# The causal mask of an attention layer: from TensorE products to a GpSimd select and a fused VectorE pass

## The edit

The mask products go. For the row maximum, VectorE adds a row mask and takes the maximum in one instruction for each head, after a small memset as a fence. For the transposed scores, GpSimd sets the exponentials above the diagonal to zero, and the value products wait for that. The ternary preparation becomes part of GpSimd's list of selects.

```diff
+BELOW_AT = (("scoreT", 1, 0), ("scoreT", 2, 0), ("scoreT", 4, 0))
...
+            def split_ternary(k):
+                pool.wait_ge(abs_summed, k + 1)
+                pool.partition_all_reduce(abstot[:, k:k + 1], abssum[:, k:k + 1], P, ...)
...
+                pool.tensor_scalar(below[:, k % 2], stage[:, (UP + k) % 2], tnhalf[:, k:k + 1], 1.0,
+                                   ALU.is_lt, ALU.mult).then_inc(below_done, 1)
...
+            def cut(b, first):
+                for event in ORDER:
+                    kind, p, u = event
+                    if kind != "scoreT":
+                        continue
+                    n = TJ * p + u
+                    if first and event in BELOW_AT:
+                        split_ternary(BELOW_AT.index(event))
+                    pool.wait_ge(exp_done, b * 32 + n + 1)
+                    at = slice(n % PT_SLOTS, n % PT_SLOTS + 1)
+                    pool.tensor_tensor(cut_fence[:, at], epsc[:, 0:1], epsc[:, 0:1], ALU.add)
+                    block = pt[:, n % PT_SLOTS, :, 0:P]
+                    pool.affine_select(out=block, in_=block, compare_op=ALU.is_ge, fill=0.0, base=0,
+                                       pattern=[[0, 2], [1, P]], channel_multiplier=-1).then_inc(cut_done, 1)
...
-                        dve.tensor_reduce(negm[:, p % 2, u], ps[:, 2 * s:2 * s + 2, 0:P * (u + 1)], X, ALU.max,
-                                          negate=True).then_inc(max_done, 1)
+                        dve.memset(score_fence[:, s:s + 1], 0.0)
+                        w = P * (u + 1)
+                        for h in range(2):
+                            top = dve.tensor_tensor_reduce(
+                                out=ps[:, 2 * s + h, 0:w], in0=ps[:, 2 * s + h, 0:w], in1=mask_row[:, T - w:T], scale=1.0,
+                                scalar=NEG, op0=ALU.add, op1=ALU.max, accum_out=rowmax[:, p % 2, u, h:h + 1])
+                        top.then_inc(max_done, 1)
...
-                                pe.matmul(ps[:, 2 * s + h, 0:w], q1[:, p % 2, P * u:P * (u + 1)],
-                                          keys[:, p % 4, 0:w], start=True, stop=False)
-                                mm = pe.matmul(ps[:, 2 * s + h, d:d + P], identb[:], mask_q[:],
-                                               start=False, stop=True)
+                                mm = pe.matmul(ps[:, 2 * s + h, 0:w], q1[:, p % 2, P * u:P * (u + 1)],
+                                               keys[:, p % 4, 0:w], start=True, stop=True)
...
-                                mm = pe.matmul(ps[:, 2 * s + h, 0:P], identb[:], mask_k[:],
-                                               start=False, stop=True)
...
-                        pe.wait_ge(exp_done, b * 32 + n + 1)
+                        pe.wait_ge(cut_done, b * 32 + n + 1)
```

More of the change, by code:

```diff
@@ L49 @@
 LAG = 2
+PT_SLOTS = 3
 T_BANK, PO_BANK = 6, 7
@@ L202, in layers @@
         bo = sb("bo", [P, D])
-        identb = sb("identb", [P, P], BF16)
-        mask_q = sb("mask_q", [P, P], BF16)
-        mask_k = sb("mask_k", [P, P], BF16)
+        mask_row = sb("mask_row", [P, T])
+        score_fence = sb("score_fence", [P, 3])
+        cut_fence = sb("cut_fence", [P, PT_SLOTS])
         epsc = sb("epsc", [P, TJ])
@@ L218, in layers @@
         qv = sb("qv", [P, 4 * T], F32R)
-        pt = sb("pt", [P, 3, 2, T])
+        pt = sb("pt", [P, PT_SLOTS, 2, T])
         ot = sb("ot", [P, 2, T])
@@ L227, in layers @@
         rstd = sb("rstd", [P, 2, TJ])
-        negm = sb("negm", [P, 2, TJ, 2])
+        rowmax = sb("rowmax", [P, 2, TJ, 2])
         zinv = sb("zinv", [P, TJ, 4])
@@ L297, in layers @@
         exp_done = sem("exp_done")
+        cut_done = sem("cut_done")
         pv_done = sem("pv_done")
@@ L337, in layers @@
         elog_done = sem("elog_done")
-        N_CONSTS = 13
+        N_CONSTS = 11
         block = ctx.enter_context(nc.Block())
@@ L409, in _ @@
             pool.memset(ident[:], 0.0).then_inc(const_zero, 1)
-            pool.memset(identb[:], 0.0).then_inc(const_zero, 1)
-            pool.memset(mask_q[:], 0.0).then_inc(const_zero, 1)
-            pool.memset(mask_k[:], 0.0).then_inc(const_zero, 1)
+            pool.memset(mask_row[:], 0.0).then_inc(const_zero, 1)
             pool.memset(epsc[:], EPS).then_inc(consts, 1)
             pool.memset(halfc[:], -0.5).then_inc(consts, 1)
[L415 to L420, removed]
+            pool.wait_ge(const_zero, 2)
+            pool.affine_select(out=ident[:], in_=ident[:], compare_op=ALU.not_equal, fill=1.0, base=0,
                                pattern=[[-1, P]], channel_multiplier=1).then_inc(consts, 1)
-            pool.affine_select(out=mask_k[:], in_=mask_k[:], compare_op=ALU.is_ge, fill=NEG, base=0,
-                               pattern=[[1, P]], channel_multiplier=-1).then_inc(consts, 1)
+            pool.affine_select(out=mask_row[:, T - P:T], in_=mask_row[:, T - P:T], compare_op=ALU.is_ge, fill=NEG,
+                               base=0, pattern=[[-1, P]], channel_multiplier=1).then_inc(consts, 1)
             pool.wait_ge(consts, 2)
@@ L427, in _ @@
             pool.memset(vh[:, :, :, HD + 1:32], 0.0).then_inc(consts, 1)
+            pool.wait_ge(consts, 6)
+            pool.memset(ka[P // 2:P, :, :].bitcast(F32), 0.0).then_inc(consts, 1)
+            pool.wait_ge(consts, 7)
+            pool.memset(kb[0:P // 2, :, :].bitcast(F32), 0.0).then_inc(consts, 1)
             pool.wait_ge(consts, 8)
[L430 to L433, removed]
             pool.memset(score[:, :, NE:LOGIT_PAD], NEG).then_inc(consts, 1)
@@ L445, in prepare_weights @@
                     pool.tensor_tensor(w[:, 1], staged(n), w[:, 0].bitcast(F32), ALU.subtract).then_inc(split_end, 1)
[L448 to L464, removed]
@@ L466, in prepare_weights @@
-                pool.tensor_tensor(tsgd[:], tscale[:, 1:2], tscale[:, 2:3], ALU.mult).then_inc(ternary, 1)
+            def split_ternary(k):
+                pool.wait_ge(abs_summed, k + 1)
+                pool.partition_all_reduce(abstot[:, k:k + 1], abssum[:, k:k + 1], P,
+                                          bass.bass_isa.ReduceOp.add).then_inc(scale_step, 1)
+                pool.wait_ge(scale_step, 4 * k + 1)
+                pool.tensor_scalar(tscale[:, k:k + 1], abstot[:, k:k + 1], 1.0 / (FF * D), TEPS,
+                                   ALU.mult, ALU.add).then_inc(scale_step, 1)
+                pool.wait_ge(scale_step, 4 * k + 2)
+                pool.tensor_scalar(thalf[:, k:k + 1], tscale[:, k:k + 1], 0.5, 0.0,
+                                   ALU.mult, ALU.add).then_inc(scale_step, 1)
+                pool.tensor_scalar(tnhalf[:, k:k + 1], tscale[:, k:k + 1], -0.5, 0.0,
+                                   ALU.mult, ALU.add).then_inc(scale_step, 1)
+                pool.wait_ge(scale_step, 4 * k + 4)
+                if k == 2:
+                    pool.wait_ge(split_end, 5)
+                pool.tensor_scalar(below[:, k % 2], stage[:, (UP + k) % 2], tnhalf[:, k:k + 1], 1.0,
+                                   ALU.is_lt, ALU.mult).then_inc(below_done, 1)
@@ L494, in rest @@
                 rstd_of(b * 3 + 3, 1)
+            def cut(b, first):
[12 more added lines that the diff above has]
+                                       pattern=[[0, 2], [1, P]], channel_multiplier=-1).then_inc(cut_done, 1)
+                if first:
+                    pool.tensor_tensor(tsgd[:], tscale[:, 1:2], tscale[:, 2:3], ALU.mult).then_inc(ternary, 1)
             pads()
             prepare_weights()
+            cut(0, True)
             pool.wait_ge(bias_loaded, 64)
@@ L500, in _ @@
                 rest(b, True)
+                cut(b + 1, False)
             rest(B - 1, False)
@@ L587, in attention @@
                             aux = qkt[:, :, 2 * p:2 * p + 2, AUX]
-                            dve.tensor_copy(aux, negm[:, p % 2]).then_inc(m_part, 1)
+                            dve.tensor_scalar(aux, rowmax[:, p % 2], -1.0, None, ALU.mult).then_inc(m_part, 1)
                             dve.wait_ge(m_part, b * NP + p + 1)
-                            dve.tensor_tensor(qkt[:, :, 2 * p:2 * p + 2, AUX + 1], negm[:, p % 2],
-                                              aux.bitcast(F32), ALU.subtract).then_inc(m_ready, 1)
+                            dve.scalar_tensor_tensor(qkt[:, :, 2 * p:2 * p + 2, AUX + 1], rowmax[:, p % 2], -1.0,
+                                                     aux.bitcast(F32), ALU.mult, ALU.subtract).then_inc(m_ready, 1)
                         if first and (p, u) in TERNARY_AT:
@@ L817, in attention @@
                         act.wait_ge(scored_t, b * 32 + n + 1)
-                        if n >= 3:
-                            act.wait_ge(pv_done, b * 32 + n - 2)
-                        act.activation(pt[:, n % 3, :, 0:w], ps[:, 2 * s:2 * s + 2, 0:w], ACT.Exp,
+                        if n >= PT_SLOTS:
+                            act.wait_ge(pv_done, b * 32 + n - PT_SLOTS + 1)
```

(19 more changed lines are left out.)

## What the kernel has to compute

```python
att = jnp.einsum('bhtd,bhsd->bhts', q, k) / sqrt(16)       # layer 0, per batch and head: 512 x 512
mask = jnp.triu(jnp.full((T, T), neg), k=1)                # a token sees itself and those before it
w = jax.nn.softmax(att + mask, axis=-1)
z = jnp.einsum('bhts,bhsd->bhtd', w, v)
...
def ternary_quant(w):                                      # of W_up, W_gate, W_down
    scale = jnp.mean(jnp.abs(w)) + EPS
    return jnp.clip(jnp.round(w / scale), -1, 1) * scale
```

## Baseline

| | |
|---|---|
| median of 3 runs | 1105.41 us (1103.58 to 1106.61) |
| span of the profiled execution | 1104.4 us |
| TensorE busy (matmul) | 1000.9 us, 91% |
| VectorE / ScalarE / GpSimd busy | 562.6 / 490.8 / 302.0 us |
| row maximum (L582), 128 times | 104.3 us, mean 822 ns |
| exponential (L820), 128 times | 89.2 us, mean 703 ns |
| value products (L1057), 512 | 91.8 us, mean 446 ns |
| stretch 193 to 284 us (attention, second batch) | TensorE 81.16, VectorE 46.76, ScalarE 40.79, GpSimd 1.90 us busy |

### Profiler output for the unedited kernel

One profiled execution on the slowest core, in us unless ns is written; L12 is line 12 of the kernel. 1 busy time (PEld: TensorE's weight loads), 2 busy tenths in 40 slices (PEclk: granted clock), 3 DMA queues, 4 the chain that ended last, 5 costly groups with the idle time before them and its releaser, 6 DMA issues. The chain is left out here.

```text
span 1104.4 us, 15673 instructions
## 1 busy us (share of the span) xinstructions
PE 1000.9 (91%) x5480; PEld 758.9 (69%) x5480; DVE 562.6 (51%) x1133; ACT 490.8 (44%) x809; POOL 302.0 (27%) x281
## 2 busy tenths in 40 slices
PE   5888898899798998888997896989999999999997
PEld 4654687554686664777554784868888888888885
DVE  4575456652466653465653354334444544544544
ACT  3553345454344454444544342334444444444442
POOL 7053141000331000321000402433444433444431
PEclk9898899999899999899999986999999999999999
DMA  4110000100101000101001011563222333222302
GB/s 135 42 40 1 20 1 20 39 1 1 34 1 36 22 1 9 26 1 58 1 1 14 1 58 57 90 161 125 65 77 67 104 104 102 61 80 71 104 1 77
DMA packets 26102, 52.71 MB, mean 48 GB/s; under 512 B 1920, under 2 KB 20992, under 8 KB 22720
## 3 DMA queue, kind: packets, MB, share of 16 engines
q1 hardware_dynamic: 24704, 46.30, 14.4%
q10 hardware_dynamic: 1344, 5.64, 2.1%
HBM read 42.10 MB, written 5.64 MB: 43 GB/s over the span
## 5 line engine op out<-in xcount | busy, mean ns | idle before, releaser
L1315 POOL TENSOR_TENSOR ys<-y,ys 128x512 fp32r<-128x512 f32 x96 | 124.6, 1298 | 239.1 <-ACT ys L1354 239.1
L1440 PE MATMUL ps<-xt,w_odd 128*128 128x512 f32 x576 | 143.8, 399 | 5.0 <-DVE y L1400 5.0
L582 DVE TENSOR_REDUCE negm<-ps 128x2 f32<-128x256 f32 (+3 forms) x128 | 104.3, 822 | 77.4 <-PE ps L1037 76.5
L1440 PE MATMUL ps<-xt,big 128*128 128x512 f32 x576 | 142.1, 397 | 0.7 <-PEq L177 0.7
L1440 PEld LDWEIGHTS ps<-xt,w_odd 128*128 128x128 f32 x576 | 109.1, 190 | 31.7 <-DVE y L1400 5.4
L1440 PEld LDWEIGHTS ps<-xt,big 128*128 128x128 f32 x576 | 110.2, 191 | 25.7 <-issue 1.0
L1394 DVE TENSOR_TENSOR gate<-ps,h 128x512 f32<-128x512 f32 x88 | 60.9, 692 | 123.6 <-ACT h L1342 123.6
L820 ACT ACTIVATE pt<-ps 128x1024 f32<-128x1024 f32 (+3 forms) x128 | 89.2, 703 | 69.0 <-PE ps L1043 68.7
L403 POOL TENSOR_TENSOR vareps<-mv,epsc 128x2 f32<-128x2 f32 x32 | 7.0, 218 | 347.9 <-DVE mv L520 347.9
L1400 DVE TENSOR_TENSOR y<-routing,act_h 128x512 f32<-128x512 f32 x88 | 64.9, 738 | 72.7 <-ACT act_h L1344 64.2
L1354 ACT ACTIVATE ys<-y 128x512 fp32r<-128x512 f32 x96 | 60.9, 634 | 90.6 <-DVE y L1400 84.3
(11 more groups left out here) (179 smaller groups left out, 1810.0 us busy)
## 6 DMA issues: line engine op xcount, KB each, us to landing
routing<-routing_kept SPq DMA_DIRECT2D x22, 1024.0 KB
wstage<-w_in SPq DMA_DIRECT2D x36, 256.0 KB, 3.0
xt<-xt ACTq DMA_DIRECT2D x4, 1024.0 KB, 4.7
xin<-x_in SPq DMA_DIRECT2D x4, 512.0 KB, 4.3
x_kept<-xres SPq DMA_DIRECT2D x4, 512.0 KB, 2.9
x<-x_kept SPq DMA_DIRECT2D x1, 2048.0 KB, 27.5
out<-x SPq DMA_DIRECT2D x4, 512.0 KB, 3.5
stage<-wqkv_in SPq DMA_DIRECT2D x2, 768.0 KB, 4.7
```

The source lines that it names most:

```text
L582: dve.tensor_reduce(negm[:, p % 2, u], ps[:, 2 * s:2 * s + 2, 0:P * (u + 1)], X, ALU.max, negate=True).then_inc(max_done, 1)
L1315: pool.tensor_tensor(ys[:, n % 4, 1], y[:, n % 2], ys[:, n % 4, 0].bitcast(F32), ALU.subtract)\
L1440: mm = pe.matmul(ps[:, 3 * r + k], w13s[slot][:, l, k, kh, P * s:P * (s + 1)], xt4[:, 2 * KH * c + KH * q + kh], start=i == 0, stop=i == l ...
```

## Timing with the edit

Change in run time: +4.9%.

The changed kernel took 1160.22 us (median of 4 runs, 1159.06 to 1160.95) against 1106.01 us for the kernel before (4 runs, 1103.58 to 1107.68): a ratio of 1.0493, 95% interval 1.0474 to 1.0511, so slower by about 54 us.

What follows compares the result with a forecast made beforehand. The prediction took TensorE, working in program order, to bound the attention of layer 0; full steps -24, head +7, tail +2 and ternary rounds +46 summed to +31 us, giving 1136 us, range 1112 to 1162.

Steps and rivals of the forecast that it cites:

- The main cause: First-batch attention: three GpSimd selects wait behind ternary rounds of 21.3 us, and value products behind them hold TensorE; largest term.
- The size of the rounds: Ternary rounds in GpSimd's list: 3 x 18 = +54 us, less some 8 us they already cost, so +46 us.
- the gain from the mask products: Attention on TensorE: without mask products, full steps gain about 1.0 us each, 24 of them, -24 us.
- head and tail steps: First two steps of each batch lose about 0.9 us each on VectorE, +7 us; tail steps cost +2 us.
- 0.08 us per mask: TensorE in attention: estimated saving per removed mask product, weight load included; 1.3 us for the 16 of a full step.
- VectorE has room in full steps: Added row-maximum work on VectorE fits in full steps, but not in a batch's first two, about +0.9 us each.
- The rival that was named: Rounds overlap with waits and cost 15 us in all, masks save 2 us a step: about 1090 us; faster 0.1.

## Looking back

### Why the prediction was right on the direction, and what it mis-sized

The forecast was slower, 1136 us within 1112 to 1162; the measured time is 1160.22 us, inside the range, 2 us from its upper end. Both misses below point the same way, up; a slightly narrower range would have missed.

**The main cause was named rightly.** The change makes GpSimd's selects part of the chain exponential, select, value product, and puts three rounds of ternary preparation (sum over partitions, scale, comparison) into the same in-order list. Three selects of the first batch wait behind rounds of 21 to 22 us, and TensorE, in order behind the value product, idles for 18, 19 and 17 us. With the sum and the comparison left out of the rounds the changed kernel took 1100.12 us instead of 1160.22: the rounds cost it 60 us. In the kernel before, where they ran beside the attention, leaving them out won 7.4 us (1106.91 to 1099.52). The difference of the two, 52.7 us, is the loss (1160.22 against 1106.91 in these runs) but for 0.6 us.

**The size of the rounds was too low.** The forecast took 3 x 18 = 54 us less 8, so 46 us net; it was 60.1 less 7.4, so 52.7. The waits themselves were well sized (54 us on the three products). What the sum had no term for is TensorE's clock after a wait: in the first attention TensorE was busy 70.99 us, and 65.28 us for the same 366 products in the kernel with the rounds left out, so 5.7 us. That the clock makes all of these is argued from the rows and not shown by a run of its own. In two stretches of 4 us at the end of such waits the granted clock was 0.50, which is 1.2 of 2.4 GHz, as columns of the changed kernel show (length, busy times, clock before the last two):

```profile
98.00:102.00 4.00, 3.28 (x11) 1.62 (x12) 0.00 (x0) 0.00 (x0) 1.19 (x5) 0.50 0.01 4
...
136.00:140.00 4.00, 3.48 (x11) 1.82 (x12) 0.00 (x0) 0.42 (x1) 0.99 (x4) 0.50 0.00 0
```

Four value products behind the first wait took 1.92 us, where the same four took 1.05 us in the second batch. The Trainium skill ("TensorE: Matmul & The Clock Gate", section "What's actually happening") names these two clocks and says that the lower one is the default and activity lifts it; the trace agrees, with 0.50 behind waits of 17 to 19 us.

**The step that failed is the gain from the mask products.** The forecast gave a full step of eight score units -1.0 us, 24 times, and +9 us for head and tail steps: -15 us. Measured, the two kernels with the rounds left out lie 0.6 us apart (1100.12 with the new form of the mask, 1099.52 with the old), so the gain was nothing within the noise; their four attentions differ by +1.2, -0.8, -0.7 and +0.5 us. The saving on TensorE itself was there, and larger than the 0.08 us per mask of the forecast: a product on 512 columns with its mask took 0.36 us from one product to the next in the kernel before, and 0.23 us without. In the second batch, the six full steps gained 2.8 us together instead of 6, and of the attention's forecast gain of 3.7 us (6 less 1.8 at the head and 0.5 at the tail) 0.9 us were left.

- *Inside full steps.* The distance between the first exponentials of neighbouring steps fell by 0.6 us and not by 1.0, and only in four of a batch's seven intervals (three from 8.6 to 8.0 us, one from 9.0, the step that the forecast had read, to 8.4). Timeline of the changed kernel in such a step (start us, us, engine line op, tiles):

```profile
279.52 0.66 PE L1038 MATMUL ps<-ident,big 128*128 128x128 f32 x4
280.07 0.14 DVE L599 DVE_READ_ACCUMULATOR2_ANT rowmax<- 128x1 f32 x1
280.26 0.45 PE L1058 MATMUL ps<-qv,ka 128*128 128x384 f32 x1
...
286.16 0.41 PE L1072 MATMUL ps<-pt,vh 128*32 128x128 f32 x4 [0.55 <-POOL pt L503]
286.50 0.66 PE L1038 MATMUL ps<-ident,big 128*128 128x128 f32 x4
286.91 0.31 PE L1054 MATMUL ps<-ka,qv 128*128 128x128 f32 x1
```

  The last four value products of the step wait 0.55 us for the select. And four transposes, which take 0.41 us up to the next product at 286.50, are followed by it only after 0.74 us at 279.52: that product needs the PSUM slot of the first score unit, whose row maximum ends with the accumulator read at 280.07. The forecast said that VectorE has room in full steps; its share of busy time has, but the first unit's maximum, behind a copy of the keys, ends last there. Without these two waits, 0.9 us together, the step would by these rows have gained about 1.5 us.
- *At the head of a batch.* From the first score to the first exponential 10.9 us against 10.3 in the second batch: +0.6 us (forecast +1.8 for two steps). TensorE waited 1.9 us there for VectorE's copy of the keys (1.4 before), and behind that its granted clock was 0.50, where it had stayed at 1.00 before (204 to 207 us); no run tells how much of the 0.6 us this is. Columns of the changed kernel, as above:

```profile
258.00:261.00 3.00, 2.88 (x11) 1.83 (x11) 3.00 (x19) 1.14 (x2) 0.00 (x0) 0.50 0.01 3
```

- *At the tail.* The last interval between exponentials grew from 6.6 to 7.3 us, and the stretch from the last of them to the output projection from 8.3 to 8.8 us: +1.2 us (forecast +0.5).

With the fused maximum alone, GpSimd free of selects and half of the mask products gone, the second attention took 75.31 us against 77.23 before and 76.35 in the changed kernel: the VectorE half of the change gains 1.9 us, and the other half, selects for the rest of the mask products, loses 1.0 us of it. That kernel still took 1106.45 us against 1106.91, as the stretch behind the attention, up to the next one, grew from 83.17 to 85.20 us. Most of it shows at its start. From the output projection to the first product of the feed-forward it is 10.8 us in the kernel before, 12.5 us with the fused maximum alone and 12.2 us in the changed kernel. VectorE pauses there in the midst of the normalization in both kernels with the fused maximum (3.9 and 3.5 us), where the kernel before has such a pause on TensorE. First the changed kernel, then the kernel before:

```profile
336.08 0.43 DVE L527 BATCH_NORM_STATS2 stats<-xres 128x6 f32<-128x256 f32 x1 [3.50 <-issue]
```

```profile
286.26 1.12 PE L948 MATMUL ps<-ident,xn 128*128 128x128 f32 x4 [3.20 <-issue]
```

Nothing that the profile shows ends these pauses; their cause stays open.

**The rival that was named** (rounds that overlap with waits and cost 15 us in all, masks that save 2 us a step, about 1090 us; with the forecast's own start and other terms this adds up to 1105.4 - 48 + 7 + 2 + 15 = 1081) is ruled out by the same runs: leaving the rounds out won 60 us, and a full step gained 0.6 us.

### What to carry to other kernels

An engine that is idle most of the time is not free for a step of the critical chain: look for the longest thing in its in-order list, since a small step put behind it waits for all of it. Here 0.6 us of fence and select waited for 22 us, three times, and taking 7.2 us out of each round took 18.6 us off the kernel. And work taken off a nearly full engine pays only where that engine is what ends last; here two new waits, for a PSUM slot and for a select, took 0.9 us of the 1.5 us that a step could have gained. Equal times of two kernels don't show that nothing changed: with the fused maximum alone 1.9 us were won in an attention and 2.0 us lost behind it.

### What the runs showed of the hardware that was not expected

**A sum over partitions on GpSimd costs far more than its record.** It is recorded at 0.40 us, but 5.6 to 6.0 us of idle time stood before each of the three in the changed kernel and 7.0, 7.7 and 6.8 us after each. Nothing that the profile shows ended them, but for the first one's gap before, which it puts down to ScalarE; with the comparison moved to VectorE the same gaps stood there (5.7 to 6.3 and 7.1 to 8.7 us), ended by nothing in all three. The Trainium skill ("GPSIMD Engine Reference", section "2.1 Instruction dispatch") says that the first call to a freshly loaded kernel pays about 6 us for loading its code, with no visible instruction; the gap before agrees in size, but here it stands before every one of the three calls. That it is code loading is not shown by these runs, and what fills the gap after is left open too.

**GpSimd's comparison holds a small VectorE instruction until it ends.** VectorE's operation on 8 elements per partition, SBUF to SBUF, takes 0.18 us when no such comparison runs (69.39 below); three of them took 3.30, 4.14 and 2.82 us in the kernel with the fused maximum alone. Its timeline, first VectorE's and then GpSimd's comparisons:

```profile
57.98 3.30 DVE L594 TENSOR_SCALAR big<-rowmax 128x8 fp32r<-128x8 f32 x1
69.39 0.18 DVE L594 TENSOR_SCALAR big<-rowmax 128x8 fp32r<-128x8 f32 x1
78.58 4.14 DVE L594 TENSOR_SCALAR big<-rowmax 128x8 fp32r<-128x8 f32 x1
...
101.09 2.82 DVE L594 TENSOR_SCALAR big<-rowmax 128x8 fp32r<-128x8 f32 x1
...
54.08 7.18 POOL L464 TENSOR_SCALAR below<-stage,tnhalf 128x2048 bf16<-128x2048 f32 x1
75.51 7.18 POOL L464 TENSOR_SCALAR below<-stage,tnhalf 128x2048 bf16<-128x2048 f32 x1
96.70 7.18 POOL L464 TENSOR_SCALAR below<-stage,tnhalf 128x2048 bf16<-128x2048 f32 x1
```

The comparisons end at 61.26, 82.69 and 103.88 us, the three slow operations at 61.28, 82.72 and 103.91. In the kernel before, the cast at the same place took 2.96, 4.75 and 2.46 us. In its first attention TensorE waited 7.4 us for VectorE's copy of the keys, which stands behind that cast, and 2.0 us with the rounds left out, so this is at least part of the 7.4 us that the rounds cost it. The same comparison on VectorE took 1.3 to 1.5 us instead of 7.18.
